# Eight-tile values product, mean-free first-pass output weights and one-operation head scaling in a wavelet attention kernel

### Which function is being tuned?

```python
# dwt2: four half-size bands of 2x2 blocks; idwt2: its inverse; _layernorm over the last axis
def _axial_mhsa(x, p):                      # HEADS, KD = 4, 32
    g, b, wq, bq, wk, bk, wv, bv, wp, bp = p
    scale = KD ** (-0.5)
    for axis in (1, 2):
        X = _layernorm(x, g, b)
        Q = (X @ wq + bq).reshape(B, H, W, HEADS, KD)
        K = (X @ wk + bk).reshape(B, H, W, HEADS, KD)
        V = (X @ wv + bv).reshape(B, H, W, HEADS, KD)
        # axis 1: attention along H for each column; axis 2: along W for each row
        A = softmax(einsum(Q, K) * scale); Y = einsum(A, V)
        x = Y.reshape(B, H, W, HEADS * KD) @ wp + bp
    return x

def reference(x, ...):                      # x: 4 x 128 x 128 x 32, float32
    cur, hps = x, []
    for _ in range(2):
        w = _dwt2(cur); hps.append(w[..., 32:]); cur = w[..., :32]
    cur = cur + 0.25 * _axial_mhsa(cur, lp_p)
    for l in (1, 0):
        # the three detail bands, mixed by mix_ws[l], through attention as a batch
        att = _axial_mhsa(batched_mixed(hps[l], mix_ws[l]), hp_p)
        cur = _idwt2(concatenate([cur, hps[l] + 0.25 * 0.6 ** (1 - l) * att]))
    trend = moving_average(cur, 25)          # along axis 1
    # real FFT along axis 1 of cur - trend, the 64 lowest modes through a complex
    # 64 x 64 matrix for each channel, inverse FFT
    return trend + filtered
```

### What does the change do?

In a fine unit, the product for slot s and line part p writes to the partitions 32s to 32s+31, and the two parts go to two PSUM banks; before, it wrote to the partitions 64(s%2)+32p onward of one bank. The second bank is the one of the queries, so that the values product also waits for the copy of the queries; the transposed tokens move to the bank of the values product and, in TensorE's order, ahead of the outputs. The first pass multiplies by output weights with their mean over the channels taken off, made on VectorE in the steps -1 to 2 and 8 to 11, so that in the second pass the sums, the shift and the centering go away. Two multiplications by the reciprocals become one. VectorE takes the variances ahead of the heads, ScalarE exponentiates after the copy of the values product, four buffers in place of two take the loads of the second pass, and one mode product at the end comes a step later.

```diff
-STATS, SCALE, TOKENS, LOAD, STORE = 4, 3, 2, 5, 4
+STATS, SCALE, TOKENS, LOAD, STORE = 4, 3, 2, 6, 4
 VALUES = 4
+LOADS = 4
...
+FIRST_WEIGHT_STEPS = {-1: 0, 0: 1, 1: 2, 2: 3}
 COARSE_WEIGHT_STEPS = {8: 0, 9: 1, 10: 2, 11: 3}
+LATE_WEIGHT_STEPS = {16: 0, 18: 1, 20: 2, 22: 3}
...
-        ps_q = pb("ps_q", [PART, 512])
         ps_out = pb("ps_out", [PART, 2, 512])
-        ps_u = pb("ps_u", [PART, 512])
-        low_products = [ps_u[:, 0:PART], ps_u[:, PART:2 * PART]]
-
-        ps_mode = lambda g: ps_q[:, :] if g == HEAD_GROUPS else ps_score[:, 2 + g % 2]
-        ps_spectral = lambda g: (ps_u[:, :], ps_out[:, 0])[g] if g < HEAD_GROUPS else (ps_q, ps_u)[g % 2][:, :]
+
+
+        ps_pair = pb("ps_pair", [PART, 2, 512])
+        ps_u, ps_q = ps_pair[:, 0], ps_pair[:, 1]
+        low_products = [ps_out[:, 0, 0:PART], ps_out[:, 0, PART:2 * PART]]
+
+        ps_mode = lambda g: ps_score[:, 2 + g % 2]
+        ps_spectral = lambda g: ps_out[:, g] if g < HEAD_GROUPS else (ps_q, ps_u)[g % 2]
...
-                sp.wait_ge(s_cent, p - 1)
+                sp.wait_ge(s_z, p - LOADS + 1)
...
-                    dst = fine[band].rearrange("q (h j w f) c -> h j w q (f c)", h=2, j=4, w=2)
+                    dst = fine[band].rearrange("q (h j f) c -> h j q (f c)", h=2, j=4)
                     for part in range(2):
-                        sp.dma_start(dst[part][j], ring[:, PART * part:PART * (part + 1)]).then_inc(done, 16)
+                        sp.dma_start(dst[part][j], half_rows(ring, part)).then_inc(done, 16)
...
+                if place_of(p)[0].rows:
+
+                    pool.wait_ge(s_var, p)
+                    nc.gpsimd.tensor_tensor(x_square[:, :], source_of(p), source_of(p), ALU.mult).then_inc(s_square, 1)
+                    return
...
+                    tokens = source_of(p).rearrange("p (s cp c) -> p s cp c", cp=2, c=CH)
...
-                for b in reversed(range(2)):
-                    nc.vector.tensor_tensor(by_head_bank[:, b], outs[:, b, :, 0:CH], by_bank[:, b].unsqueeze(2).to_broadcast([PART, 2 * UNITS, CH]),
-                                            ALU.mult).then_inc(s_scaled, 1)
+                nc.vector.tensor_tensor(by_head_bank, outs[:, :, :, 0:CH], by_bank.unsqueeze(3).to_broadcast([PART, 2, 2 * UNITS, CH]),
+                                        ALU.mult).then_inc(s_scaled, 1)
+
+            heads_of = lambda a: a.rearrange("p (h c) -> p h c", c=CH)
+
+            def center_weights(st):
+
+                k = (HIGH, LOW).index(st)
+                dve.wait_ge((s_wcopy, s_lowcopy)[k], 1)
+                src = heads_of(high_weights[:, :] if st == HIGH else low_weights[:, PART:2 * PART])
+                nc.vector.tensor_reduce(w_sum[:, st], src, AX.X, ALU.add).then_inc(s_wsum, 1)
+                dve.wait_ge(s_wsum, k + 1)
+                nc.vector.scalar_tensor_tensor(out=w_centered[:, st], in0=w_sum[:, st].unsqueeze(2).to_broadcast([PART, HEADS, CH]),
+                                               scalar=-1.0 / CH, in1=src, op0=ALU.mult, op1=ALU.add).then_inc(s_wcenter, 1)
+
+            def first_weights(part):
+
+                rows, cols = slice(CH * part, CH * (part + 1)), slice(AUG * part, AUG * part + CH)
+                dve.wait_ge(s_wcenter, 1)
+                nc.vector.tensor_copy(w_first[rows, HIGH, :, cols], w_centered[rows, HIGH]).then_inc(s_wfirst, 1)
+
+            def late_weights(part):
+
+                rows, cols = slice(CH * part, CH * (part + 1)), slice(AUG * part, AUG * part + CH)
+                nc.vector.tensor_copy(w_out[rows, HIGH, :, cols], heads_of(high_weights[rows])).then_inc(s_wlate, 1)
 
             def coarse_weights(part):
 
-                by_head = lambda a: a.rearrange("p (h c) -> p h c", c=CH)
-                dve.wait_ge(s_wcopy, 1)
-                dve.wait_ge(s_lowcopy, 1)
+                by_head = heads_of
+                dve.wait_ge(s_wcenter, 2)
                 rows, cols = slice(CH * part, CH * (part + 1)), slice(AUG * part, AUG * part + CH)
-                unit = 2 * (part % 2) + part // 2
-                nc.vector.tensor_copy(w_out_coarse[rows, HIGH, :, cols], w_out_fine[rows, :, AUG * unit:AUG * unit + CH])
+                nc.vector.tensor_copy(w_first[rows, LOW, :, cols], w_centered[rows, LOW])
                 nc.vector.tensor_scalar(w_score[rows, LOW, :, rows], by_head(low_weights[rows, 0:PART]), KD ** -0.5, None, ALU.mult)
-                nc.vector.tensor_copy(w_out_coarse[rows, LOW, :, cols], by_head(low_weights[rows, PART:2 * PART])).then_inc(s_wcoarse, 1)
+                nc.vector.tensor_copy(w_out[rows, LOW, :, cols], by_head(low_weights[rows, PART:2 * PART])).then_inc(s_wcoarse, 1)
...
+                if pair_at(n, SCALE) is not None:
+                    variances(pair_at(n, SCALE))
                 if segment_of(n - 3):
                     scale_heads(n - 3)
-                if pair_at(n, SCALE) is not None:
-                    variances(pair_at(n, SCALE))
-                if pair_at(n, STATS) is not None:
+                if pair_at(n, STATS) is not None and not place_of(pair_at(n, STATS))[0].rows:
...
+                if n == min(FIRST_WEIGHT_STEPS):
+                    center_weights(HIGH)
+                if n in FIRST_WEIGHT_STEPS:
+                    first_weights(FIRST_WEIGHT_STEPS[n])
+                if n in LATE_WEIGHT_STEPS:
+                    late_weights(LATE_WEIGHT_STEPS[n])
+                if n == min(COARSE_WEIGHT_STEPS):
+                    center_weights(LOW)
                 if n in COARSE_WEIGHT_STEPS:
                     coarse_weights(COARSE_WEIGHT_STEPS[n])
...
+                    rows = slice(CH * part, CH * (part + 1))
                     copy(w_score[rows, HIGH, :, rows], by_head(ps_score[rows, 0, 0:PART]), KD ** -0.5)
-                    last = copy(w_out_fine[rows, :, AUG * unit:AUG * unit + CH], by_head(ps_score[rows, 1, 0:PART]))
-                last.then_inc(s_wcopy, 1)
+                copy(high_weights[:, :], ps_score[:, 1, 0:PART]).then_inc(s_wcopy, 1)
...
-                nc.scalar.activation(z_t[:, p % 2], ps_q[:, 0:2 * PART], ACT.Identity, bias=1.0).then_inc(s_ztc, 1)
+                nc.scalar.activation(z_t[:, p % 2], ps_u[:, 0:2 * PART], ACT.Identity, bias=1.0).then_inc(s_ztc, 1)
...
-                copy(u_t[:, u % 2].rearrange("p (h w q) -> p h w q", h=HEADS, q=seg.queries),
-                     ps_u.rearrange("p (w h q) -> p h w q", h=HEADS, q=seg.queries)).then_inc(s_uc, 1)
+                if seg.fine:
+
+                    copy(u_t[:, u % 2].rearrange("p (h part q) -> p h part q", h=HEADS, part=2),
+                         ps_pair[:, :, 0:2 * PART].rearrange("p part (h q) -> p h part q", h=HEADS)).then_inc(s_uc, 1)
+                else:
+                    copy(u_t[:, u % 2].rearrange("p (h w q) -> p h w q", h=HEADS, q=seg.queries),
+                         ps_u.rearrange("p (w h q) -> p h w q", h=HEADS, q=seg.queries)).then_inc(s_uc, 1)
...
-                if segment_of(n):
-                    exponentials(n)
                 if segment_of(n - 2):
                     copy_attended(n - 2)
                 if pair_at(n, SCALE) is not None:
                     deviations(pair_at(n, SCALE))
+                if segment_of(n):
+                    exponentials(n)
...
-                before = min(first_unit(p) - TOKENS + 2, STEPS)
+                before = first_unit(p) - TOKENS - 2
                 if before > 0:
-                    pe.wait_ge(s_qc, before)
+                    pe.wait_ge(s_uc, before)
                 for cp in range(2):
                     cols = slice(PART * cp, PART * (cp + 1))
-                    last = nc.tensor.transpose(ps_q[:, cols], z[:, p % 2, cols], identity)
+                    last = nc.tensor.transpose(ps_u[:, cols], z[:, p % 2, cols], identity)
...
+                if u >= 4:
+                    pe.wait_ge(s_uc, u - 3)
...
+                pe.wait_ge(s_ztc, sum(first_unit(k) <= u + 2 + TOKENS for k in range(PAIRS)))
+                pe.wait_ge(s_qc, min(u + 4, STEPS))
                 for k in range(g.chunks):
                     cp = k if g.rows else u - first_unit(p)
                     for s in range(CHUNK):
-                        row, col = (HALF * (s % 2), 2 * k + s // 2) if g.fine else (0, CHUNK * k + s)
                         asked = slice(g.slot * s + g.asked * k, g.slot * s + g.asked * (k + 1))
                         for part in range(g.parts):
 
-                            keys, chans = slice(g.length * part, g.length * (part + 1)), slice(row + CH * part, row + CH * (part + 1))
-                            last = mm(ps_u[chans, g.asked * col:g.asked * (col + 1)], values[keys, p % VALUES, CHUNK * cp + s],
-                                      prob_t[keys, u % 2, asked], start=True, stop=True)
+                            keys = slice(g.length * part, g.length * (part + 1))
+                            if g.fine:
```

(74 more changed lines are left out.)

### Where does the old version spend its time?

How to read it: one execution, slowest core, us unless ns; L and a number is a source line. 1 busy time by engine, 2 the same in 40 slices (tenths; PEclk the granted TensorE clock), 3 DMA queues, 4 the chain that set the end, 5 groups by cost and what they waited for, 6 DMA issues and landing times.

```text
span 297.8 us, 13572 instructions; the slowest of 8 cores (294.9 to 297.8 us)
## 1 busy us (share of the span) xinstructions
PE 269.2 (90%) x5736; PEld 228.6 (77%) x5736; DVE 241.2 (81%) x485; ACT 181.7 (61%) x375; POOL 154.7 (52%) x243
## 2 busy tenths in 40 slices
PE   0798599999979999999999999999799999979984
PEld 0687578787848787998887878898688888867973
DVE  2897988899989977677778788767867899896785
ACT  2934467766755767666566777666667768645312
POOL 6273346465516444664445546877656577416400
PEclk9999999999979999999999999999999999998999
DMA  6970000610000000000011212122213321120113
GB/s 145 235 98 2 4 2 2 135 43 13 17 18 3 21 22 13 12 18 23 20 28 23 35 39 39 37 53 54 44 29 74 47 46 28 35 67 23 36 30 143
DMA packets 38200, 13.09 MB, mean 44 GB/s; under 512 B 32283, under 2 KB 35867, under 8 KB 38140
## 3 DMA queue, kind: packets, MB, share of 16 engines
q1 hardware_dynamic: 38140, 12.22, 19.8%
HBM read 6.71 MB, written 4.19 MB: 37 GB/s over the span
## 4 chain that ended last, share of the span: by engine, by line
PE 86%; DVE 5%; issue 4%; ACT 2%; DMA 2%; SPq 0%; ACTq 0%
PE ps_q L1143 17%; PE ps_u L1209 16%; PE ps_out L1224 15%; PE ps_score L1188 14%; PE ps_score L1172 13%; PE ps_q L1129 3%; PE ps_score L1106 2%; DVE row_sums L844 2%; DMA narrow_in<-in_narrow 2%; DVE spectral L720 1%; PE ps_u L1117 1%; DVE row_max L729 1%; PE ps_q L1117 1%; DVE prob L739 1%; PE ps_score L1283 1%
## 5 line engine op out<-in xcount | busy, mean ns | idle before, releaser
L729 DVE TENSOR_REDUCE row_max<-ps_score 128x16 f32<-128x1024 f32 (+1 forms) x48 | 52.3, 1089 | 28.4 <-PE ps_score L1172 28.2
L929 ACT ACTIVATE prob_t<-ps_score 128x512 f32<-128x512 f32 x84 | 46.5, 595 | 31.7 <-PE ps_score L1188 29.7
L1143 PE MATMUL ps_q<-z_t,w_score 128*128 128x128 f32 x384 | 57.0, 291 | 3.0 <-issue 2.4
L615 POOL TENSOR_TENSOR z<-x_centered,x_rstd 128x256 f32<-128x256 f32 x32 | 19.8, 619 | 69.9 <-ACT x_rstd L1033 69.9
L1209 PE MATMUL ps_u<-prob_t,values 64*32 64x256 f32 (+3 forms) x1280 | 53.3, 300 | 0.0
L1188 PE MATMUL ps_score<-wide_in,prob 128*128 128x128 f32 x336 | 46.3, 278 | 7.5 <-issue 4.0
L1143 PEld LDWEIGHTS ps_q<-z_t,w_score 128*128 128x128 f32 x384 | 47.4, 194 | 6.7 <-issue 3.9
L929 ACT ACTIVATE q_t<-ps_q 128x512 f32<-128x512 f32 x48 | 28.7, 597 | 37.1 <-PE ps_q L1143 37.1
L1172 PEld LDWEIGHTS ps_score<-z_t,q_t 32*64 32x64 f32 x3072 | 38.2, 132 | 15.4 <-issue 14.8
L739 DVE TENSOR_TENSOR prob<-ps_score,row_max 128x512 f32<-128x512 f32 x72 | 46.4, 686 | 1.2
L1188 PEld LDWEIGHTS ps_score<-wide_in,prob 128*128 128x128 f32 x336 | 37.4, 143 | 11.8 <-issue 11.0
(11 more groups left out here) (113 smaller groups left out, 313.8 us busy)
## 6 DMA issues: line engine op xcount, KB each, us to landing
x_rows<-in_x SPq DMA_DIRECT2D x8, 256.0 KB, 6.5
fine<-out_ring SPq DMA_DIRECT2D x24, 64.0 KB
x_in<-fine SPq DMA_DIRECT2D x24, 64.0 KB, 2.8
out<-row_diffs SPq DMA_DIRECT2D x4, 256.0 KB, 2.5
fine_out<-out_ring SPq DMA_DIRECT2D x12, 64.0 KB
x_rows<-fine_out SPq DMA_DIRECT2D x24, 32.0 KB
coarse_rows<-low SPq DMA_DIRECT2D x4, 128.0 KB, 3.4
x_rows<-high SPq DMA_DIRECT2D x2, 256.0 KB, 4.2
```

What stands on the lines that cost most here:

```text
L729: nc.vector.tensor_reduce(most, src, AX.X, ALU.max).then_inc(s_max, 1)
L929: copy = lambda out, src, scale=1.0: nc.scalar.activation(out, src, ACT.Copy, scale=scale)
L1143: last = mm(out, w_score[:, g.weights, head], tokens, start=True, stop=True)
```

### What were the times without the change?

| | before |
|---|---|
| median of 3 runs | 300.6 us (300.04 to 301.32) |
| profiled execution, its own time | 299.98 us |
| span of its slowest core | 297.8 us (all cores 294.9 to 297.8) |
| TensorE (PE) busy | 269.2 us, 90% |
| VectorE (DVE) busy | 241.2 us, 81% |
| ScalarE (ACT) busy | 181.7 us, 61% |
| GpSimd (POOL) busy | 154.7 us, 52% |
| chain that ended last | PE 86%, DVE 5%, issue 4%, ACT 2%, DMA 2% |

### What was predicted before the run?

Fine steps were taken as bounded by two nearly level paths, TensorE and a loop of waits through ScalarE's copies. 300.6 - 4.5 (TensorE) - 2.5 (VectorE) + 1.2 (start) = about 295 us, range 289.5 to 301.

### What happened to the run time?

Change in run time: +2.7%.

The changed kernel takes 308.99 us (median of 4 runs, 307.38 to 309.94) against 300.63 us before: 1.0272 times the time before, interval 1.0222 to 1.0321. It is slower by 8.4 us where 295 us were forecast, and lies above the range of 289.5 to 301 us.

The account below looks back on a forecast made before the run.

Parts of the forecast that it names:

- The values product: Fine steps, TensorE: halving its 1.01 us frees 18 us over 36 units, but only about 0.1 us a step counts: 3 to 4 us.
- the copies on ScalarE end last: Fine step: transposed weights' copies end at 241.28, so scores at 241.47 could start only about 0.1 us earlier.
- VectorE in the second pass: Removing 16 sums of 409 ns each, with their shifts, where VectorE is late: 2 to 3 us gained over 16 steps.
- The step from which the lateness of VectorE was read: Profiled step with scores at 241.47: row maxima start 1.31 us later, against an estimated 0.95 us without other work.
- The start: Centred weights add about 2 us of VectorE work near the start, of which 1 to 1.5 us is charged.
- The other side: Strongest slower case: loop does not shorten, other costs 2 us, giving 302.5 us; slower by over 0.5% had chance 0.15.
- the loop of waits: Fine step: scores, row maxima, first half of subtraction, transposed weights, two ScalarE copies, next scores; almost level with TensorE's path.
- the later exponentials: Slower case: one of three costs, with start weights and the values product's new wait, together 2 us.
- the new wait on the query copies: Slower case: the values product waits on query copies; with start weights and later exponentials it costs 2 us.

### Why was the prediction wrong?

**The main cause.** The changed kernel is 8.4 us slower, and 7.1 us of it come from where its program crosses the boundaries of the 256-instruction blocks in which TensorE's instructions are fetched. In the ten fine steps of the second pass between the row maxima of units 37 and 47 most crossings fall late in the scores, and TensorE stands there until the next block is in: 0.4 to 2.4 us, nearly once a step. With 46 idle products at the start of TensorE's program, which move every crossing by 183 instructions and alter nothing else, the same kernel takes 301.9 us instead of 309.0; with 64 of them, which move the crossings by almost a whole block (255), it takes 309.8. The kernel before, moved by 35 instructions, goes from 300.5 to 306.1 us.

**How the change brought it about.** The 46 added waits moved most crossings out of the queries and outputs into the scores; that alone, in the kernel before, takes the ten steps from 54.5 to 59.1 us. In the scores a pause delays all that follows at once: the row maxima need every score, and the subtraction, the transposed weights, their copies on ScalarE and the next scores wait in a row behind them. With the crossings at like places the changed kernel needs 60.7 us. The shorter values product is not shown to be the reason: where it paused, TensorE came to the crossing a median 1.61 us after that product's start in the changed kernel and 1.66 us in the kernel before so moved, as the scores wait for ScalarE's copies. Where the 1.6 us between 59.1 and 60.7 come from stays open.

**The step that failed.** The prediction summed the gains and costs of products and vector operations and took the rest of TensorE's time as given. "Issue" stood in the chain before with 4% and in pauses of 1.6, 0.3 and 0.5 us in the second pass; it was not asked what they were, nor that a changed count of instructions would move them. That term, taken as 0, measured 7.8 us in the ten steps. The changed kernel lost 9.9 us to crossings there: 60.7 us, against 50.9 with the crossings moved by 183 instructions. The kernel before lost 2.1: 54.5 us, against 52.4 moved by 219. The gains fell short as well: with the crossings moved the changed kernel still took 301.9 us, not 295.

**The values product.** It was said that the product would halve and that only about 0.1 us a step would count, since the copies on ScalarE end last. The mechanism held: TensorE now waits for those copies 33 times, 9.6 us in all. The size was smaller: 0.05 us a step (a step of the undisturbed first pass went from 4.99 to 4.95 us, rounded), and 0.4 us over units 2 to 32. Of the 0.19 us between the end of the copies and the scores the forecast counted 0.1 as gain; 0.15 us are still there after the change, so 0.04 came. The forecast of 3 to 4 us for 36 units was some twice what 0.05 us a step allows.

**VectorE in the second pass.** 2 to 3 us over 16 steps were forecast from the sums that went. With the crossings out of the way in both kernels the ten fine steps went from 52.4 to 50.9 us: 1.5 us, together with the product's part. Of that, 1.1 us lie in three steps, which went from between 5.34 and 5.37 us to between 4.95 and 5.02. The step from which the lateness of VectorE was read took 5.34 us too, so it stood for three of the ten and not for 16.

**The start.** 1 to 1.5 us were charged for the centred weights; units 0 to 2 take 1.4 us more, as charged. The centering of the coarse bands' weights in step 8 was not charged: the step takes 6.41 us in place of 5.14, with or without the moved crossings. It is one reason why units 2 to 32 gain no more than 0.4 us in all.

**The end.** Nothing was charged; it takes 0.9 us more. Two mode products now go ahead of the last values product, where one did. On the slowest core the clock fell too. Its windows from 270 to 278 us after (busy us and count of each engine, granted clock, DMA share, GB/s):

```profile
...
270.00:274.00 4.00, 2.04 (x41) 1.36 (x40) 3.93 (x6) 1.18 (x3) 0.64 (x1) 0.89 0.46 99
274.00:278.00 4.00, 3.44 (x16) 3.43 (x16) 2.39 (x4) 1.81 (x3) 2.27 (x3) 0.50 0.14 31
...
```

After a stretch in which TensorE was busy for 2.0 of 4 us, its clock is at 0.50, the lower of its two levels (1.2 of 2.4 GHz), for 4 us, and that core's end takes 35.7 us. Cores 2, 4 and 5, busy for 2.0 to 2.2 us in the same stretch, keep the full clock there and take 34.0, 33.3 and 33.6 us. The kernel before has such a fall on its slowest core too (0.57 from 266 to 270 us, and 33.4 us for the end). No run separates the clock from the order of the products.

**The other side.** The strongest way to a slower time was said to be that the loop of waits does not shorten, and that the start's weights, the later exponentials and the new wait on the query copies cost 2 us, for 302.5 us. The loop shortened by only 0.05 us a step and the start was real; the list of TensorE's waits shows no time on the query copies, and no run tried the later exponentials alone. With its crossings moved the kernel came close to that time, at 301.9 us, but the cause that took it past 302.5 us was not among those named.

With the crossings at like places in both kernels (the changed one moved by 183 instructions, the one before by 219) the change costs 3.5 us, not 8.4: 301.9 against 298.35. In the medians of the cores it gains 1.5 us in the ten fine steps and loses 1.3 at the start, 2.1 in the coarse units (25.9 against 23.7, where one pause is left on five of eight cores) and 0.5 at the end. What the change would be worth with no pause at all was not tried.

### What carries over to other kernels?

Read "issue" on an engine that runs many short instructions as a possible instruction fetch: count its queue, and see whether the pauses sit at one place modulo the block, and how long before them the block's packet started. If they do sit at one place, a changed count of instructions, even of waits, can move a kernel by some 2%, so compare two versions at several places of the crossings before calling one of them better.

### What was not expected of the hardware?

Instructions that do nothing, added where TensorE waits anyway, changed the time of one kernel from 309.0 to 301.9 us, and of the other from 300.5 to 306.1 us. In the stretch from 205 to 268 us a pause ended 0.9 to 1.6 us after the end of the fetch's packet on all cores, whichever kernel it was. What starts a fetch was not found: on core 3, in most fine steps, its packet started within 0.3 us of the values product's start in the changed kernel, 0.2 to 0.7 us after it with 46 products added at its start and 1.8 to 2.6 us after it with 24, so that it followed the crossing only in part.
